# A two-layer graph network: the order of scatters and gathers in the first edge stage, and two buffers for sums and indices

## What was changed

In GpSimd's order for a batch, a scatter is now followed by two gathers each time (before: four gathers, scatter, two, scatter, two, scatter, scatter). `summed` and `s_idx` become pairs that alternate by batch (`summed`/`summed_b`, `s_idx`/`s_idx_b`, which were there for the second edge stage), and the copies into them wait for the scatters of the batch before the last instead of those of the last. The loops of GpSimd, VectorE and ScalarE now hold two steps each, with some more steps ahead of them.

```diff
-            def scatter(b, j):
+            def scatter(b, u, j):
                 before, = counts(pool, 16 * (J * b + j))
                 pool.wait_ge(const_pool, CONSTS)
                 if is_past(b, 1) or j > 0:
                     pool.wait_ge(added, before)
                 nc.gpsimd.indirect_dma_start(
-                    x1, bass.IndirectOffsetOnAxis(ap=s_idx[:, j:j + 1], axis=0),
-                    summed[:, j, :], None, compute_op=ALU.add).then_inc(added, 16)
-
-            def body(i):
+                    x1, bass.IndirectOffsetOnAxis(ap=r_idx[u][:, j:j + 1], axis=0),
+                    r_sum[u][:, j, :], None, compute_op=ALU.add).then_inc(added, 16)
+
+            def body(i, u):
                 add, fetch = exists(i - 2), exists(i + 2)
                 if fetch:
                     targets_may_be_gathered(i + 2)
-                    gather(i + 2, range(J, 2 * J))
+                    gather(i + 2, (J, J + 1))
                 if add:
                     pool.wait_ge(sum_ready, i - 1)
                     pool.wait_ge(sidx_ready, i - 1)
-                    scatter(i - 2, 0)
+                    scatter(i - 2, u, 0)
+                if fetch:
+                    gather(i + 2, (J + 2, J + 3))
+                if add:
+                    scatter(i - 2, u, 1)
                 if fetch:
                     sources_may_be_gathered(i + 2)
                     gather(i + 2, (0, 1))
                 if add:
-                    scatter(i - 2, 1)
+                    scatter(i - 2, u, 2)
                 if fetch:
                     gather(i + 2, (2, 3))
                 if add:
-                    scatter(i - 2, 2)
-                    scatter(i - 2, 3)
+                    scatter(i - 2, u, 3)
...
-            with pool.Fori(2, NB - 2) as i:
-                body(i)
+            with pool.Fori(2, NB - 3, 2) as i:
+                for u in range(2):
+                    body(i + u, u)
...
-            def scatter_rows(b):
-
-                dve.wait_ge(key_kept, b + 1)
-                if is_past(b, 1):
-                    dve.wait_ge(added, 16 * J * b)
-                nc.vector.tensor_copy(s_idx[:], s_keys[:, bass.ds(b, 1), :].rearrange("p b j -> p (b j)")
+            def scatter_rows(b, u):
+
+                kept, copied = counts(dve, b + 1, 16 * J * (b - 1))
+                dve.wait_ge(const_pool, CONSTS)
+                dve.wait_ge(key_kept, kept)
+                if is_past(b, 2):
+                    dve.wait_ge(added, copied)
+                nc.vector.tensor_copy(r_idx[u][:], s_keys[:, bass.ds(b, 1), :].rearrange("p b j -> p (b j)")
                                       ).then_inc(sidx_ready, 1)
...
-            def tile_sums(b):
+            def tile_sums(b, u):
                 act.wait_ge(sum_psum, b + 1)
-                if is_past(b, 1):
-                    act.wait_ge(added, 16 * J * b)
-                nc.scalar.copy(summed[:].rearrange("p j d -> p (j d)"), ps_a[:, 0:512]).then_inc(sum_ready, 1)
+                if is_past(b, 2):
+                    act.wait_ge(added, 16 * J * (b - 1))
+                nc.scalar.copy(r_sum[u][:].rearrange("p j d -> p (j d)"), ps_a[:, 0:512]).then_inc(sum_ready, 1)
```

More of the change, by code:

```diff
@@ L567, in _ @@
             for i in range(2):
-                body(i)
-            with pool.Fori(2, NB - 2) as i:
-                body(i)
+                body(i, i)
+            with pool.Fori(2, NB - 3, 2) as i:
+                for u in range(2):
+                    body(i + u, u)
             for i in range(NB - 2, NB + 2):
-                body(i)
+                body(i, i % 2)
             node_scales(second)
@@ L778, in scores_first, with softmax @@
                 nc.vector.tensor_tensor(ov, sv, own, ALU.mult).then_inc(soft, 1)
-            def softmax(b):
+            def softmax(b, u):
                 ov = own_sc[:].rearrange("p (n e) -> p n e", e=EG)
@@ L792, in softmax @@
                 if exists(b - 2):
-                    scatter_rows(b - 2)
+                    scatter_rows(b - 2, u)
                 dve.wait_ge(ex_ready, b + 1)
@@ L877, in body @@
                 if exists(i):
-                    softmax(i)
+                    softmax(i, u)
                 elif exists(i - 2):
-                    scatter_rows(i - 2)
+                    scatter_rows(i - 2, u)
                 if exists(i):
@@ L890, in _ @@
             queries(0)
[L891 to L894, removed]
+            for i in range(4):
+                body(i, i % 2)
+            with dve.Fori(4, NB - 3, 2) as i:
+                for u in range(2):
+                    body(i + u, u)
             for i in range(NB - 2, NB + 2):
-                body(i)
+                body(i, i % 2)
             node_pass(second)
@@ L1153, in body @@
                 if exists(i - 2):
-                    tile_sums(i - 2)
+                    tile_sums(i - 2, u)
                 if exists(i + 1):
@@ L1167, in _ @@
             values(0)
[L1168 to L1173, removed]
+            for i in range(4):
+                body(i, i % 2)
+            with act.Fori(4, NB - 3, 2) as i:
+                for u in range(2):
+                    body(i + u, u)
+            for i in range(NB - 2, NB + 2):
+                body(i, i % 2)
             node_pass(second)
```

## What the kernel has to compute

```python
h = jnp.maximum(_layernorm(x, axis=-1), 0.0)
# layer 0
Q = (h @ Wq.T + bq).reshape(-1, 8, 32)
K = (h @ Wk.T + bk).reshape(-1, 8, 32)
V = (h @ Wv.T + bv).reshape(-1, 8, 32)
scores = jnp.einsum('ehd,egd->ehg', Q[src], K[dst]) * scale
attn = jax.nn.softmax(scores, axis=-1)
msg = jnp.einsum('ehg,egd->ehd', attn, V[dst]).reshape(-1, 256)
msg = msg + edge_emb[edge_type_3]
x = x + segment_sum(msg @ Wo.T + bo, src, N)
h = jnp.maximum(_layernorm(x, axis=-1), 0.0)
# layer 1
hr = jnp.einsum('nd,rdo->rno', h, weight)
agg = segment_sum(hr[edge_type_8, src], dst, N)
x = x + relu(agg + h @ self_loop_weight + bias)
```

## The kernel as it stood

| what | value |
|---|---|
| time, median of 3 | 4050.49 us |
| span of the profiled execution | 4048.1 us |
| GpSimd (POOL) busy | 2842.5 us, 70% |
| TensorE (PE) busy | 2865.1 us, 71% |
| VectorE (DVE) busy | 2700.0 us, 67% |
| ScalarE (ACT) busy | 2672.5 us, 66% |
| scatters of the first edge stage (line 537) | 392, 1607 ns each |
| idle time of GpSimd before them | 394.7 us, of it 291.3 until a scatter had landed |
| gathers issued from 1000 to 2000 us | 388, eight a batch: 20.62 us a batch |
| busy from 1500 to 2000 us | PE 424.15, DVE 308.40, ACT 335.10, POOL 352.62 |
| granted TensorE clock there | 0.94 of full |

### Its profile

How to read it: one execution, slowest core, us unless ns; L and a number is a source line. 1 busy time by engine, 2 the same in 40 slices (tenths; PEclk the granted TensorE clock), 3 DMA queues, 4 the chain that set the end, 5 groups by cost and what they waited for, 6 DMA issues and landing times.

```text
span 4048.1 us, 114464 instructions
## 1 busy us (share of the span) xinstructions
PE 2865.1 (71%) x40968; PEld 2064.9 (51%) x40968; DVE 2700.0 (67%) x6578; ACT 2672.5 (66%) x6035; POOL 2842.5 (70%) x2198
## 2 busy tenths in 40 slices
PE   0068888888888888888888305777777777775666
PEld 0056766666767766777777202333333333332655
DVE  6656666665666666666666486777777777776887
ACT  6856666666666666666666496666666666665765
POOL 3456776676676776777776356888888888887776
PEclk9999999999999999999999557999999999998787
DMA  9924444444444444444444593333333333333898
GB/s 357 405 70 90 90 90 89 90 85 89 88 89 89 90 90 89 90 89 86 90 89 88 135 342 97 41 41 41 41 41 41 41 41 41 41 41 71 323 346 309
DMA packets 455449, 464.95 MB, mean 115 GB/s; under 512 B 68474, under 2 KB 372159, under 8 KB 455412
## 3 DMA queue, kind: packets, MB, share of 16 engines
q1 hardware_dynamic: 301610, 333.94, 25.5%
q0 software_dynamic: 150528, 128.58, 22.5%
q10 hardware_dynamic: 3274, 2.02, 0.2%
HBM read 207.44 MB, written 205.43 MB: 102 GB/s over the span
## 4 chain that ended last, share of the span: by engine, by line
issue 29%; DMA 25%; POOL 24%; ACT 6%; PE 4%; DVE 4%; POOLq 1%; SPq 1%; ACTq 0%; DVEq 0%
DMA x<-summed,s_idx 16%; POOL hg L514 8%; POOL hg L578 5%; POOL x L537 5%; POOL agg_odd L595 4%; DMA hg<-h,g_idx 3%; DMA agg<-summed_b,s_idx_b 2%; POOL agg L595 2%; DMA k_blk<-x 2%; DMA a_blk<-x 1%; ACT summed L1080 1%; DVE stats L678 1%; PE psum L1458 1%; DMA agg<-summed,s_idx 1%; ACT a_turned L1057 1%
## 5 line engine op out<-in xcount | busy, mean ns | idle before, releaser
L514 POOL DMA_INDIRECT hg<-h,g_idx x784 | 794.4, 1013 | 256.7 <-issue 230.0
L537 POOL DMA_INDIRECT x<-summed,s_idx x392 | 630.0, 1607 | 394.7 <-DMA x<-summed,s_idx 291.3
L578 POOL DMA_INDIRECT hg<-h,g_idx x392 | 392.1, 1000 | 130.3 <-issue 98.8
L1447 PE MATMUL psum<-w_rel,hTs 128*128 128x512 f32 x784 | 406.0, 643 | 98.6 <-DVE own_sc L959 89.4
L492 POOL TENSOR_TENSOR rstd<-var_e,minus_half 128x7 f32<-128x7 f32 x168 | 249.6, 1485 | 269.0 <-DVE var_e L685 182.9
L1447 PE MATMUL psum<-w_rel,hTd 128*128 128x512 f32 x784 | 383.8, 613 | 71.6 <-DVE own_sc L959 59.5
L1110 ACT COPY a_blk<-a_turned 32x1024 f32<-32x1024 f32 x392 | 409.0, 1043 | 12.3 <-DVE a_turned L826 2.8
L1123 ACT COPY k_blk<-psum 32x1024 f32<-32x1024 f32 x392 | 393.2, 1003 | 31.0 <-PE psum L1283 18.4
L1283 PE MATMUL psum<-hTd,wv 128*32 128x128 f32 x6272 | 251.7, 327 | 168.0 <-DVE q_tok L811 167.2
L1283 PEld LDWEIGHTS psum<-hTd,wv 128*32 128x32 f32 x6272 | 214.4, 132 | 189.6 <-DVE q_tok L811 184.3
L1447 PEld LDWEIGHTS psum<-w_rel,hTs 128*128 128x128 f32 x784 | 139.0, 197 | 280.5 <-DVE own_sc L959 129.2
(11 more groups left out here) (194 smaller groups left out, 8197.6 us busy)
## 6 DMA issues: line engine op xcount, KB each, us to landing
m_dense<-m_strip SPq DMA_DIRECT2D x1568, 32.0 KB
agg<-b_self SPq DMA_DIRECT2D x98, 256.0 KB
agg_odd<-zeros SPq DMA_DIRECT2D x98, 256.0 KB
k_blk<-x SPq DMA_DIRECT2D x56, 448.0 KB, 4.9
a_blk<-x SPq DMA_DIRECT2D x56, 448.0 KB, 5.0
hg<-h,g_idx POOLq DMA_INDIRECT x1176, 2.6
k_blk<-in_x SPq DMA_DIRECT2D x28, 448.0 KB, 8.0
x<-k_blk SPq DMA_DIRECT2D x28, 448.0 KB, 8.8
```

What stands on the lines that cost most here:

```text
L514: nc.gpsimd.indirect_dma_start(hg[:, s, :], None, h1, bass.IndirectOffsetOnAxis(ap=g_idx[:, s:s + 1], axis=0)).then_inc(gathered_s if s < ...
L537: nc.gpsimd.indirect_dma_start(x1, bass.IndirectOffsetOnAxis(ap=s_idx[:, j:j + 1], axis=0), summed[:, j, :], None, compute_op=ALU.add).the ...
L578: nc.gpsimd.indirect_dma_start(hg[:, J * u + j, :], None, h2, bass.IndirectOffsetOnAxis(ap=g_idx[:, J * u + j:J * u + j + 1], axis=0)).the ...
L1447: last = nc.tensor.matmul(y[:, 512 * a:512 * (a + 1)], r_T[u][:, P * j:P * (j + 1)], w_rel[:, 4 * a:4 * (a + 1), :].rearrange("p r o -> p ...
```

## On the chip

Slower: a run takes 4.6% more time than it did.

The kernel after the change takes 4235.43 us (median of four runs, 4230.40 to 4239.57) against 4052.14 us before on the same chip: ratio 1.0459, 95% interval 1.0443 to 1.0474, so 4.6% slower. The time lies above the range of the prediction.

What follows compares the result with a forecast made beforehand. GpSimd in the first edge stage bounds the kernel, through a new loop: 2.6 + 5.6 + 0.1 + 12.3 + 0.4 = 21.0 us a batch against 20.62; 0.4 us more over about 95 batches gives 40 us, so 4092 us, range 4040 to 4160.

Steps and rivals of the forecast that it cites:

- GpSimd's issues and its wait for the scatter before set the pace: First edge stage before the change: eight gathers, four scatters and a 2.69 us landing wait make GpSimd's batch 20.62 us.
- the fourth scatter's wait: GpSimd, first edge stage: 2.69 us for the third scatter's landing, nearly all of which the change would remove.
- opens a loop that costs more: First edge stage: last gather's landing, softmax, tile sums, copied sums, first scatter, next last gather; 21.0 us a turn against 20.62.
- GpSimd waits some 2.5 us for the sums: Before a batch's first scatter: only one scatter and two gathers, 5.8 us, would cover the making of the sums.
- The first term: Last gather's landing to copied sums, through softmax, ScalarE's exponent and out_e copy, and TensorE's turning and tile sums: 5.6 us.
- the half clock: TensorE's tile sums would take 1.91 instead of 1.06 us where it applies, making such batches 1.3 us longer.
- The second term: From ScalarE's copy of the sums to the start of GpSimd's first scatter: 0.1 us.
- The third term: First scatter to last gather landed: three scatters and five gathers, 12.3 us, with 0.4 for landing waits and 2.6 for landing.
- The 0.4 us allowed: GpSimd's scatters in the loop: an estimate from 0.88 us and similar waits for a landing while other stores run.
- The strongest way to the other side: First edge stage: tighter softmax chain or quicker landings close the loop in 20.0 us; kernel 3990 us; chance of faster 0.17.
- off the path: Paired sums and scatter indices free VectorE and ScalarE from waiting for the fourth scatter, a wait not on GpSimd's path.

## Afterwards

### Why the prediction was right in direction and wrong in size

The main cause of the slowdown is the loop that the new order closes. A batch's first scatter waits for its summed rows; they stand behind the softmax of a later batch; the softmax stands in VectorE's order behind the copy of gather indices, which waits for the last gather to land; and that gather stands in GpSimd's order behind the scatters before it. In the old order two scatters, a wait for a landed scatter and four gathers stood between a batch's last gather and the next first scatter, so that the sums came some 3 us early. The new order leaves one scatter and two gathers there, so the sums come late: GpSimd stands idle for 4.4 us before a batch's first scatter, where it stood 0.30. With the order alone changed the kernel took 1.0479 of the time before; with the new order and a second buffer for the gather indices, which takes the softmax from behind the gathers, 0.9640. The loop makes a batch 1.92 us longer, and that times 98 batches is 188 us, against the measured 183.

Point by point:

- That GpSimd's issues and its wait for the scatter before set the pace: right. The old order with pairs of buffers for sums and scatter indices took 1.0121 of the time, and a second gather-index buffer on top left that at 1.0117: with the old order kept, opening the way from gathers to softmax gains nothing.
- That the change removes nearly all of the fourth scatter's wait, and opens a loop that costs more: right (the wait is 0.30 us where it was 2.69). In the timeline the last gather's landing, the softmax's first steps, the exponent and the copy of `out_e`, the turning of the sources, the tile sums and the copy of the sums follow one another as forecast.
- That GpSimd waits some 2.5 us for the sums and a batch takes 21.0 us, 40 us more in all: too small. A batch takes 22.54 us, 1.92 more, and the kernel 183 us more. Two terms of the sum were mis-sized: the stretch from the last gather's landing to the copied sums, given 5.6 us, took 6.60, and the start of the scatter after the copy, given 0.1, took 1.04.

The terms, in us, averaged over the timeline from 1000 to 1500 us (21 batches of the kernel after, 22 with the added matmuls):

| stretch of the loop | forecast | after | with added matmuls |
|---|---|---|---|
| last gather landed to sums copied | 5.6 | 6.60 | 5.53 |
| sums copied to first scatter | 0.1 | 1.04 | 1.04 |
| first scatter to last gather landed | 15.3 | 14.99 | 14.94 |
| one turn | 21.0 | 22.6 | 21.5 |

The first term was taken at TensorE's full clock, with the half clock mentioned as something that happens to some batches. In the kernel after it is the usual case. TensorE comes to the turning of the sources (its transpose of the gathered source rows) early and waits there for ScalarE's `out_e` copy, 139.3 us in 44 waits instead of 61.2 in 49; after that wait the turning and the tile sums mostly run at the lower of the two clocks (1.2 of 2.4 GHz): the tile sums take 1.92 us, not 1.06, in the typical batch, and they lie in the loop (the granted clock from 1530.70 to 1532.60 us, over the tile sums of the turn shown, is 0.50). The granted clock from 1000 to 2000 us is 0.91, where it was 0.94. That this is the clock is shown by the run in which matmuls of 3.70 us filled the wait: granted clock 1.00, tile sums 1.06 us, 5.53 us for the term, and 1.0238 of the time before instead of 1.0459. So about half of the 183 us, some 90, are the lower clock. That the loop's own wait brings it on fits the other runs: from 1000 to 2000 us the tile sums took over 1.75 us in 7 of 49 batches in the kernel before, where the wait is 1.2 us on average, in 18 of 48 with the pairs of buffers alone (2.3 us), and in 32 of 44 in the kernel after (3.2 us). One wait does not settle it by itself: with the pairs alone, one of 3.52 us was followed by tile sums of 1.06 us. The Trainium skill, in "TensorE: Matmul & The Clock Gate", section "HAM oscillation — how this bites in real kernels", tells of a kernel whose waits between bursts of matmuls made the bursts begin at the lower clock; the trace here agrees, 0.91 with the waits empty and 1.00 with them filled.

The second term is a lag at GpSimd. I gave 0.1 us from the copied sums to the scatter's start, as between other engines. The trace shows about 0.9 us in most batches and 1.9 in some, 1.04 on average. A gather that waited for its indices lags by somewhat less: the copy ended at 1526.89, the gather began at 1527.66. The kernel before hid it, since its first scatter never waited. This is read from the rows; no run changed it by itself, and why some batches pay a microsecond more stays open.

The third term was slightly too large. The 0.4 us allowed for scatters that wait for a landing while other stores run did not come: from 1000 to 2000 us such waits were two, of 0.77 and 1.07 us, in 44 batches.

The strongest way to the other side that I named, a loop of 20.0 us through quicker landings, did not come; landings took 2.7 us before and after. What does shorten the loop is to take the softmax out of it: 19.0 us a batch and 0.9640 of the time, with the new order kept.

The pairs of buffers, which I had called off the path, are that in the new order (1.0459 with them, 1.0479 without, intervals that overlap). In the old order they cost 1.2%. There a gather takes 1064 ns on average instead of 1012, as some begin just after VectorE's `a_tok` or just ahead of its `earlier` (two elementwise operations with both inputs in SBUF) and take about 2 us. The longer gathers account for the cost; that the overlap makes them longer is read from the rows and not shown by a run.

### What to carry to other kernels

Before moving one engine's work apart to hide a wait, find what the moved pieces themselves wait for, and follow it round: the gap that looked like waste after the last gather was also the time in which the sums were made. A single-buffered index copy in the middle of an engine's order ties all that stands behind it to the transfer that frees it; double that buffer first, then reorder (here 0.9640 with both, 1.0459 with the new order and pairs of sums but a single buffer of gather indices, 1.0117 with the second index buffer in the old order). Where a loop passes through TensorE behind a wait, cost its matmuls at the lower clock until a row shows the higher.

### What the runs showed of the hardware

- A scatter of GpSimd that waited for ScalarE's copy starts 0.9 us after the copy's end, at times 1.9, and a gather that waited for VectorE's copy 0.77 us after it, where issues in a row are 0.30 us apart.
- Added matmuls made the kernel faster: 3.70 us of unread work a batch in TensorE's wait took the kernel from 1.0459 to 1.0238 of the time before, by a granted clock of 1.00 instead of 0.91.
- GpSimd's gather issue took 1.7 to 2.1 us instead of 0.95 when it began 0.05 to 0.39 us after the start of `a_tok` (from `pr` and `own_edge`), or 0.15 to 0.47 us ahead of that of `earlier` (from `same` and `lower`): 15 of 193 gathers in 500 us with the pairs of buffers in the old order. Overlap alone does not do it: in the kernel before, 97 gathers that overlapped `a_tok` with other starts took at most 1.48 us. This is seen in the rows; no run isolates it. The Trainium skill, in "SBUF — State Buffer", section "Who interferes with whom", says that a VectorE instruction with two SBUF inputs contends with a GpSimd instruction that reads SBUF; the long gathers agree, if the gather's issue reads its index column there, and the 97 overlapped gathers of the kernel before, 1.11 us long on average, show little of it.
